# The sines of the first head group on VectorE instead of GpSimd

### What does this kernel compute?

```python
def _L0_attn_ref(hidden_states, scales_q, ..., qw_o):
    q = _dequant_matmul(hidden_states, qw_q, scales_q)...   # (w - 8) * scale, then x @ w
    k = _dequant_matmul(hidden_states, qw_k, scales_k)...
    v = _dequant_matmul(hidden_states, qw_v, scales_v)...
    cos, sin = _rope_tables(s, hidden_states.dtype)
    q = _apply_rope(q, cos, sin)      # x * cos + rotate_half(x) * sin
    k = _apply_rope(k, cos, sin)
    scores = jnp.einsum('bhqd,bhkd->bhqk', q, k) / math.sqrt(HD)
    ...
    return _dequant_matmul(ctx, qw_o, scales_o)
```

### Which lines change?

In the first head group (g = 0) the sines of all five rotated units are multiplied on VectorE. The other groups stay as they were; the counts that the semaphores are waited for are adjusted.

```diff
+def pool_sines(g):
+    return POOL_SIN if g >= 1 else ()
+
+
+def pool_sines_to(g):
+    return sum(len(pool_sines(k)) for k in range(g))
...
                 ve.tensor_tensor(roped[g % 2][u], ps, tb(cosT), ALU.mult).then_inc(s["cos_done"], 1)
-                if u not in POOL_SIN:
+                if u not in pool_sines(g):
                     r = rot[u % 3].rearrange("p (b s) -> p b s", b=B)
                     ve.tensor_tensor(r, r, tb(sinT), ALU.mult).then_inc(s["sin_done"], 1)
...
-                if u in POOL_SIN:
+                if u in pool_sines(g):
                     pool.wait_ge(s["rot_done"], 2 * m + 2)
...
-                    pool.wait_ge(s["pool_sin"], CONSTS + g * len(POOL_SIN) + POOL_SIN.index(u) + 1)
+                    pool.wait_ge(s["pool_sin"], CONSTS + pool_sines_to(g) + POOL_SIN.index(u) + 1)
                 else:
-                    k = len([v for v in range(u + 1) if v not in POOL_SIN])
-                    pool.wait_ge(s["sin_done"], g * (G + 1 - len(POOL_SIN)) + k)
+                    k = len([v for v in range(u + 1) if v not in pool_sines(g)])
+                    pool.wait_ge(s["sin_done"], g * (G + 1) - pool_sines_to(g) + k)
...
-                pool.wait_ge(s["c_first"], CONSTS + len(POOL_SIN) * NKV + c + 1)
+                pool.wait_ge(s["c_first"], CONSTS + pool_sines_to(NKV) + c + 1)
```

### What did one profiled run look like?

One profiled execution on the slowest core, in us unless ns is written; L12 is line 12 of the kernel. 1 busy time (PEld: TensorE's weight loads), 2 busy tenths in 40 slices (PEclk: granted clock), 3 DMA queues, 4 the chain that ended last, 5 costly groups with the idle time before them and its releaser, 6 DMA issues. The chain is left out here.

```text
span 1586.9 us, 28515 instructions
## 1 busy us (share of the span) xinstructions
PE 1502.6 (95%) x11384; PEld 761.5 (48%) x11384; DVE 1062.2 (67%) x1945; ACT 903.8 (57%) x1646; POOL 473.3 (30%) x360
## 2 busy tenths in 40 slices
PE   4789998987999999999999999999999999999799
PEld 1356664443444444454545454545444444555544
DVE  6788986676656766776677677767776666645522
ACT  6567764335876665666575757565656565433311
POOL 1298880002543332333232223222322222011000
PEclk9999998988999999999999999999999999999899
DMA  9745544842323333433343334333433336501032
GB/s 338 247 133 148 155 125 133 284 124 80 94 88 94 94 77 91 100 94 74 94 100 93 75 87 101 85 81 82 106 88 74 67 94 150 168 2 42 21 101 86
DMA packets 210653, 173.24 MB, mean 109 GB/s; under 512 B 145543, under 2 KB 154152, under 8 KB 208344
## 3 DMA queue, kind: packets, MB, share of 16 engines
q1 hardware_dynamic: 209224, 171.32, 39.0%
q10 hardware_dynamic: 1296, 0.09, 0.1%
HBM read 128.08 MB, written 9.73 MB: 87 GB/s over the span
## 5 line engine op out<-in xcount | busy, mean ns | idle before, releaser
L602 PE MATMUL bank<-area 128*128 128x512 f16 (+2 forms) x1664 | 483.1, 317 | 0.0
L601 PE MATMUL bank<-area 128*128 128x512 f16 (+2 forms) x1664 | 480.7, 318 | 1.5 <-DVE area L1238 1.0
L603 PE MATMUL bank<-area 128*128 128x512 f16 (+2 forms) x1664 | 481.5, 317 | 0.0
L2160 POOL TENSOR_TENSOR area<-area 128x512 f16<-128x512 f32 x128 | 148.9, 1163 | 297.0 <-ACT area L1900 297.0
L601 PEld LDWEIGHTS bank<-area 128*128 128x128 f16 (+1 forms) x1664 | 154.2, 97 | 146.1 <-issue 15.3
L603 PEld LDWEIGHTS bank<-area 128*128 128x128 f16 (+1 forms) x1664 | 154.3, 97 | 120.9
L602 PEld LDWEIGHTS bank<-area 128*128 128x128 f16 (+1 forms) x1664 | 154.4, 98 | 113.2
L1907 ACT ACTIVATE area<-bank 128x512 f16<-128x512 f32 x128 | 76.6, 598 | 219.9 <-PE bank L603 217.7
L1427 DVE SCALAR_TENSOR_TENSOR area<-bank,area 128x512 f16<-128x512 f32 x128 | 88.5, 692 | 152.8 <-ACT area L1901 152.7
L1430 DVE SCALAR_TENSOR_TENSOR area<-bank,area 128x512 f16<-128x512 f32 x128 | 88.2, 689 | 92.2 <-ACT area L1907 92.2
L1899 ACT ACTIVATE area<-bank 128x512 f16<-128x512 f32 x128 | 79.9, 624 | 91.6 <-PE bank L603 91.6
(11 more groups left out here) (228 smaller groups left out, 2792.1 us busy)
## 6 DMA issues: line engine op xcount, KB each, us to landing
area<-in_ctx SPq DMA_DIRECT2D x16, 1024.0 KB, 8.7
xn<-in_ctxT SPq DMA_DIRECT2D x16, 1024.0 KB, 4.9
area<-in_g_q SPq DMA_DIRECT2D x33, 256.0 KB, 2.9
g_pairs<-area SPq DMA_DIRECT2D x33, 256.0 KB, 2.1
Qh<-g_pairs SPq DMA_DIRECT2D x33, 256.0 KB, 2.7
area<-in_qw_q SPq DMA_DIRECT2D x32, 256.0 KB, 2.9
area<-in_scales_q SPq DMA_DIRECT2D x32, 256.0 KB, 4.2
area<-in_qw_o SPq DMA_DIRECT2D x32, 256.0 KB, 4.0
```

What stands on the lines that cost most here:

```text
L601: nc.tensor.matmul(ps, lh, rh, start=first, stop=False)
L602: nc.tensor.matmul(ps, lh, rl, start=False, stop=False)
L603: return nc.tensor.matmul(ps, ll, rh, start=False, stop=last)
L2160: pool.tensor_tensor(ksql[:, j, :], ksq[j % 2], ksqh[:, j, :], ALU.subtract).then_inc(s["q_sql"], 1)
```

### What were the times without the change?

| what | value |
|---|---|
| median of 3 runs | 1586.68 us (1585.95 to 1588.09) |
| profiled execution | 1588.76 us, span in the profile 1586.9 us |
| TensorE (PE) busy | 1502.6 us, 95% of the span |
| VectorE (DVE) busy | 1062.2 us, 67% |
| ScalarE (ACT) busy | 903.8 us, 57% |
| GpSimd (POOL) busy | 473.3 us, 30% |
| 77 to 99 us: PE, DVE, ACT, POOL busy, of 22 us | 17.09, 18.91, 15.77, 20.85 us |
| 99 to 120 us: the same, of 21 us | 20.81, 16.10, 13.40, 17.80 us |
| 120 to 140 us: the same, of 20 us | 19.85, 18.43, 15.12, 17.92 us |
| 140 to 160 us: the same, of 20 us | 19.86, 17.03, 13.72, 15.93 us |
| 160 to 180, 180 to 200, 200 to 220, 220 to 240 us: PE busy, of 20 us each | 19.87, 19.92, 19.94, 19.86 us |
| mean granted TensorE clock | 0.974 of full speed |

### Did it help?

Run time stayed within half a per cent, down by 0.21%.

The changed kernel took 1583.19 us (median of 20 runs, 1579.81 to 1585.45), the kernel before 1586.37 us in as many (1582.2 to 1589.9): 0.9979 times as long, 95% interval 0.9971 to 0.9986. That is 3.2 us less, or 0.21%, with an interval of about 2.2 to 4.6 us.

A forecast was written before the change was run, and what follows sets the result against it. TensorE was taken to set the pace, held up by GpSimd in the first head group; 2.6 us less idle, or 2.8 by start times, was taken as 2.7, giving 1584.0 us, range 1582.1 to 1586.6.

The forecast's parts named there:

- GpSimd's order holds TensorE up in the first group: First head group: fifth weight split stands behind unit 1's sine and sum; TensorE idles 2.14 and 1.71 us for GpSimd's splits.
- The three waits that would be left: TensorE's remaining waits: 0.35 us before the value unit, about 0.4 and 0.5 before units 0 and 1 of the next group.
- The first sine, that of unit 1, is cheap on VectorE: After unit 1's cosine VectorE idled 0.48 us; a sine takes about 0.7 us undisturbed.
- the 2.6 us forecast as less idle time: TensorE, first group to unit 1 of the next: 2.14 + 1.71 - 0.35 - 0.4 - 0.5 us.
- 2.8 us by the start times: Gain read from unit 1 of the next group starting near 90.15 instead of 92.99 us on TensorE.
- The other side: VectorE's sines, stretched to 1.7 us, delay weights and cosines; TensorE waits, kernel takes 1588 us; slower by over 0.2%: 0.11.
- A lead here carries to the end: From 120 to 240 us TensorE is busy over 99% of the time, so a lead gained should last.
- The chances: Whole kernel time: faster by over 0.2% 0.38, within 0.2% 0.51, slower by over 0.2% 0.11.

### Why was the prediction right, and where a step missed?

The main cause of the gain is that TensorE waits less in the first head group for GpSimd's weight splits (the low halves of the weights, without which TensorE can't start a unit), since two sines no longer stand ahead of them in GpSimd's list. (A head group is six units of work for TensorE: 0 to 3 for the queries, 4 for the keys, and the value unit.) The four waits between unit 4 of that group and unit 1 of the next fell from 4.45 to 2.40 us, and unit 1 starts 2.00 us sooner after unit 3 of the first group (15.53 and 13.53 us, in a second profile of the changed kernel 13.52). The kernel took 1583.19 us against 1586.37, a ratio of 0.9979 (0.9971 to 0.9986), near the 1584.0 us forecast and inside the range. That the 3.2 us measured lie so near the 2.7 forecast is in part luck: the waits gave 2.0 us, and some 0.5 to 0.7 us, by an estimate from the mean clock of the runs, may have come by the clock.

- **GpSimd's order holds TensorE up in the first group.** Right. With unit 1's sine alone moved, the wait before the value unit fell from 2.14 to 0.47 us and the 1.7 us before unit 1 of the next group stayed; unit 1 started 0.79 us sooner. With unit 3's alone moved, the 2.14 stayed, and the split that unit 1 waits for was done 1.24 us sooner. The two add up to the 2.0 us of the change. The same move made in the second group, where TensorE hardly waits for GpSimd, gained 0.3 us by its trace. This is shown by the traces; the times of these three kernels (0.9990, 0.9989 and 0.9991 of the kernel before) can't be told apart.
- **The three waits that would be left: 0.35, 0.4 and 0.5 us.** Measured 0.48, 0.39 and 0.48.
- **The first sine, that of unit 1, is cheap on VectorE.** This step missed. The prediction counted what the new sine costs VectorE, and not what it costs GpSimd: the sine starts on VectorE just ahead of GpSimd's split of unit 4, which then takes 1.60 instead of 1.15 us, so that TensorE's wait before unit 4 grew from 0.60 to 1.05. With both sines left out the split took 1.16 us and the wait 0.61, and with unit 3's sine alone moved 1.15 and 0.60, so it is this neighbour. That is 0.45 us of the 2.6 us forecast as less idle time; with 0.13 more before the value unit and little changed in the other two it leaves 2.05.
- **2.8 us by the start times.** Too high: 2.00. The forecast start of unit 1 at 90.15 us leaves 5.3 us for the value unit and unit 0 ahead of it without their waits; they took 5.56 us before and 5.62 after. The rest is the sine's cost to GpSimd again. The sum of the waits was the better of the two ways.
- **The other side: the added sines take 1.7 us, and TensorE comes to wait for VectorE.** It didn't: none of the four waits is for VectorE, though VectorE was busy for 21.51 of 22 us from 77 to 99 us, and the new sines took 1.08 and 1.16 us. But VectorE still acts through GpSimd, whose splits took 1.60 us beside it; with both sines left out TensorE would gain another 0.89 us.
- **A lead here carries to the end.** Right up to the last of the eight groups: with 1.7 us taken out for each drop of the clock, the changed kernel is 2.0 us ahead there too, in both of its profiles. For the end of the kernel the times agree with it: at equal mean clock the changed kernel is 2.5 us below the kernel before (95% interval 1.7 to 3.4).

The chances were off in one respect: within 0.2% was held likelier than faster by more, and the measured 0.21% lies just beyond that line, with an interval to both sides of it.

What stays open is the difference between the 2.0 us of the trace and the medians' 3.2 us. In two sets of runs the changed kernel's mean clock was higher, 0.97725 against 0.9764 and 0.9783 against 0.9777, and a run takes 0.8 to 0.9 us less for each 0.001, so 0.5 to 0.7 us may come by the clock; the rest is within the interval of 2.2 to 4.6 us. Whether the shorter waits raise the clock or chance does, these runs don't settle: the move in the second group, worth 0.3 us by its trace, had 0.9771 against 0.9764 too.

On who slows whom, the Trainium skill, page "SBUF — State Buffer", section "Who interferes with whom", says that a VectorE instruction with two inputs in SBUF contends with a GpSimd instruction that reads SBUF, and one with at most one such input, outside VectorE's two-port modes, does not. The trace agrees: the cosine, which reads one input from a PSUM bank, took 0.69 us beside GpSimd's sum, while the sine, with both in SBUF, took 1.08 beside that sum and the split, and 0.68 undisturbed.

### What carries over to other kernels?

Look at the waits of the bounding engine stage by stage: a helper that is idle for 70% of the whole span can still be late in the one group where nothing else fills the time, and work taken off it pays there and nowhere else. When work moves from one of two engines that slow each other to the other, count for both what runs beside it at its new place, and which of the two starts first; here the moved sine, started just ahead of GpSimd's split, cost 0.45 us of the 2.5 us that the other waits gave. And before two profiles are compared, take out what the clock did in each: here three drops against one made 3.4 us, where the change made 2.0.

### What did the runs show of the hardware?

- TensorE's clock fell from 2.4 to 1.2 GHz (granted clock 0.50 from 99 to 102 us in the kernel before) for short stretches, at different places in executions of the same stage, and it stayed low while the engine was busy without a break (5.00 of 5.00 us at 98 to 103 us, mean clock 0.66). Each drop took about 1.7 us of work. The Trainium skill, page "TensorE: Matmul & The Clock Gate", section "What's actually happening", says that the clock gate is set by how busy TensorE has been recently. Ahead of the drop at 98 us TensorE had been idle for 0.99 of 6 us, but ahead of the one at 228 us it was busy for 7.86 of 8 us and ahead of the one at 180 us in the changed kernel for 7.85 of 8, so idle time alone doesn't explain those two.
- VectorE's and GpSimd's instructions with both inputs in SBUF seem to take turns, so that the one that starts second is the one that grows: with GpSimd's split ahead, the split took 1.15 us and VectorE's weight 1.62 (0.69 undisturbed); with VectorE's sine ahead, the split took 1.60. That they take turns is read from the ends of these rows and was not tested by a run of its own.
- A drop cost nothing where TensorE waited anyway: in the profile of the move in the second group the clock fell between 84 and 92 us (0.79), the wait of 1.71 us shrank to 0.19, and the next unit started at the same distance (15.52 and 15.53 us).
- The times of two profiled executions can mislead on a change of this size: they lie 6.4 us apart, where the medians are 3.2 and the changed stretch 2.0.
